# A fused attention and expert layer: PSUM banks, loop form and place of the output projection changed

## The chip, the cores and the metric

The kernel runs on one core of a Trainium2 chip. The metric is the device time of one execution in microseconds. Three runs of the kernel before took 1774.02, 1784.79 and 1783.15 us; the median is 1783.15 us.

## The reference

The input is `x` of 8 batches, 1024 tokens and 256 channels, all in float32. Each batch goes through two parts.

1. An attention part with 16 heads of 32 channels. Queries and keys are passed through a softmax over each head's 32 channels; keys are mixed with the key of the token before ("smear"); the scores are plain products q k, masked causally, with a decay on half of the heads, and divided by their row sums. A gate `silu(p)` multiplies the result, and `W_out` brings it back to 256 channels, followed by a layernorm.
2. An expert part. A router gives each token a weight; the 127 tokens with the largest weights of the batch are gathered, go through attention among themselves (16 heads of 16 channels, rotary positions, a mask) and through an MLP of 1024 hidden channels, and are written back. All other tokens pass by it.

```
h = _layernorm(x) * (1 + ca) + sa
x = x + ga * attention(h)                 # v, p, q, k projections; scores; W_out
h = _layernorm(x) * (1 + cb) + sb
x = x + gb * expert(h)                    # top_k, gather, attention, gelu MLP, scatter
```

## The kernel before

A batch is cut into eight **slots**, one tile of 128 tokens each (`slot_work`, t = 8 b + i). Every engine has its own program, written in order; semaphores tie them together. The attention part of a tile runs in its slot; its input layernorm runs three slots ahead, its z transposes two slots ahead, its q and k projections one slot ahead, and its output projection (`output`, L804) with the second layernorm one slot behind.

The expert part of batch b - 1 is spread over the slots of batch b. Each slot has four places, `hook(4i)` to `hook(4i+3)`, and the table `PART_AT` says which step stands in which: for example the threshold ("thr") in place 8, "place" in 9, the one-hot index in 10, the transposes of the gathered rows ("hnT") in 16, the q, k, v projection in 17, the scores in 20 and 21, `wo` in 25, `w1` in 27, the transposes of the gelu's result ("gT") in 28 and `w2` in 29. Seven batches (1 to 7) carry such a part in their slots; the last batch's expert part runs at the end.

The order of TensorE in a slot is: transposes of q (L846), smeared and transposed keys (L825), k projection of the next tile (L747 to L757, bank 1), v and p projections (banks 4 and 5; their bias waits for `ogT_ready` of the tile before), `hook(4i)`, the first half of the scores (`scores(0)`, L812), the transposes of the keys back (L866), the q projection of the next tile (bank 0), the z transposes (L740), the denominators (L797; they wait for VectorE's gating, L1507, and for GpSimd's `qz`, L587), the second half of the scores (`scores(2)`, L812), `hook(4i+1)`, the output projection of the tile before (L804), the state products U (L895), the products with the state (L902), the transposes of the gate (L789), `hook(4i+2)`, the products of the probabilities and the values (L912) and `hook(4i+3)`.

The order of VectorE is: maximum and shift of the next tile's keys (L1450, L1458), running key sums (L1483), `hook(4i)`, gating (L1507), first mask product (L1588), key sums and shift of the next tile's queries (L1462), reciprocals of the denominators (L1493), second mask product (L1604), `hook(4i+1)`, layernorm work on the output y of the tile before (L1513 to L1546), the gated output ogT (L1500) and `hook(4i+2)`.

PSUM has eight banks here. The transposed keys (L866) and U (L895) stand in bank 6, which the expert part uses too, with bank 7. So TensorE's program has `settle` (L1061): ahead of L866 and L895 it waits until the expert step that last wrote banks 6 and 7 has been read. In return, places 4i+2 and 4i+3 wait until ScalarE has copied U out (`u_ready`). ScalarE copies the transposed keys to `k_nat` (L1214).

Batches 1 to 6 are a loop of the engines (`Fori`) on all five engines; batch 0 and batch 7 are written out ahead of it and behind it. Inside the loop the counts that semaphores are compared with are held in registers (`enter_loop`, `leave_loop`).

## Time and profile before

| | |
|---|---|
| median of three runs | 1783.15 us |
| the profiled execution | 1780.96 us |
| its span, first to last instruction | 1779.2 us |
| instructions | 45220 |
| mean granted TensorE clock | 0.862 of full |
| ScalarE busy, GpSimd busy | 688.6 us (39%), 778.8 us (44%) |

The page cuts the span in 40 slices. The digit is the busy share of a slice in tenths, and PEclk the granted clock of TensorE in tenths of full speed:

```profile
PE   3399997898889998898889988899878998899245
PEclk8689998898888898789978898798989899898656
```

The first two slices are the setup, the last three or four the expert part of the last batch, which has no attention beside it. In between the eight batches follow each other. A share of busy time is an average over slots with different limits, so the rows further down look at single slots.

The instruction queue of the DMA engines moved 2.41 MB:

```profile
q8 instruction: 147, 2.41, 0.6%
```

### The profile page before, as it was taken

The page shows a single profiled execution, that of the slowest core. Times are in us where ns is not written, and L with a number is a line of the kernel's source. Part 1 is how long each engine was busy: PE and PEld are TensorE (multiplying, and loading weights), DVE is VectorE, ACT ScalarE, POOL GpSimd, SP SyncE. Part 2 cuts the span into 40 slices and gives each one's busy share as a digit, 9 for nine tenths or more (in the row PEclk, how much of TensorE's full clock was granted, in tenths as well). Part 3 has the DMA queues.
Part 4 walks back from the last instruction along what each step waited for, and adds up shares of the span by engine and source line. Part 5 has one row for each costly group of instructions (what it writes and reads, how often), then busy time and mean ns, then how long its engine had stood idle before and what let it go on. Part 6 is the DMA issues. An engine that isn't in the chain of part 4 may idle for free.

```text
span 1779.2 us, 45220 instructions
## 1 busy us (share of the span) xinstructions
PE 1491.5 (84%) x17176; PEld 1016.2 (57%) x17176; DVE 1293.0 (73%) x3389; ACT 688.6 (39%) x1311; POOL 778.8 (44%) x1125
## 2 busy tenths in 40 slices
PE   3399997898889998898889988899878998899245
PEld 1166665575557665676566665576555765566233
DVE  6579898776887679766977678876787768875421
ACT  2443453434534444343524434353534344342221
POOL 3445545534463354534554344633455244632300
PEclk8689998898888898789978898798989899898656
DMA  6000110100110010100111001100101001100000
GB/s 194 27 8 26 32 44 16 43 14 20 40 33 23 16 47 8 40 22 17 46 14 40 16 20 37 37 25 11 47 16 43 11 22 40 32 13 10 25 15 3
DMA packets 66449, 53.17 MB, mean 30 GB/s; under 512 B 32816, under 2 KB 60096, under 8 KB 66240
## 3 DMA queue, kind: packets, MB, share of 16 engines
q1 hardware_dynamic: 40992, 43.76, 7.7%
q0 software_dynamic: 25248, 6.49, 2.3%
q8 instruction: 147, 2.41, 0.6%
q14 instruction: 62, 0.51, 0.1%
HBM read 32.12 MB, written 17.87 MB: 28 GB/s over the span
## 4 chain that ended last, share of the span: by engine, by line
PE 39%; DVE 21%; issue 17%; POOL 11%; ACT 9%; DMA 1%; SPq 1%; POOLq 0%; DVEq 0%; ACTq 0%
PE ps L804 5%; PE ps L812 4%; PE ps L747 3%; PE ps L749 3%; PE ps L750 2%; PE ps L797 2%; POOL rs L550 2%; PE ps L1038 2%; PE ps L825 2%; DVE qkt L1483 2%; PE ps L1050 2%; DVE big L1648 2%; PE ps L1015 2%; PE ps L866 1%; DVE stage L1604 1%
## 5 line engine op out<-in xcount | busy, mean ns | idle before, releaser
L550 POOL TENSOR_TENSOR rs<-ve,nhalf 128x1 f32<-128x1 f32 x192 | 125.3, 653 | 373.2 <-DVE ve L1418 373.0
L747 PE MATMUL ps<-Whl,zT 128*128 128x512 f16 x512 | 206.6, 403 | 7.2 <-ACT zT L1158 7.0
L593 POOL TENSOR_TENSOR gate<-gate,rec 128x512 f32<-128x512 f32 x64 | 67.3, 1052 | 327.0 <-DVE rec L1493 326.8
L749 PE MATMUL ps<-Whl,zT 128*128 128x512 f16 x512 | 205.2, 401 | 0.0
L750 PE MATMUL ps<-Whl,zT 128*128 128x512 f16 x512 | 203.9, 398 | 0.0
L1450 DVE TENSOR_REDUCE qk_max<-ps 128x16 f32<-128x512 f32 x128 | 87.7, 685 | 148.4 <-PE ps L757 143.4
L804 PE MATMUL ps<-Wo_s,ogT 128*128 128x256 f32 x512 | 167.2, 484 | 4.0 <-DVE ogT L1500 4.0
L812 PE MATMUL ps<-qkt 32*128 32x128 f32 x2048 | 165.7, 302 | 0.1
L812 PEld LDWEIGHTS ps<-qkt 32*128 32x128 f32 x2048 | 139.4, 203 | 15.4 <-issue 12.4
L1174 ACT ACTIVATE qk_e<-qk_e,w_max 128x512 f32<-128x512 f32 x128 | 92.1, 719 | 127.4 <-DVE qk_e L1458 82.2
L804 PEld LDWEIGHTS ps<-Wo_s,ogT 128*128 128x128 f32 x512 | 120.6, 244 | 30.6 <-issue 6.9
L1164 ACT ACTIVATE z<-hbuf,z_shift,rs 128x256 f32<-128x256 f32 x64 | 38.4, 600 | 208.3 <-POOL z_shift L558 208.3
L866 PE MATMUL ps<-ident,qkt 128*128 128x128 f32 x256 | 49.5, 324 | 62.4 <-DVE GE L1662 29.2
L797 PE MATMUL ps<-blocks,qkt 128*128 128x4 f32 x512 | 72.5, 265 | 28.1 <-POOL qkt L587 22.4
L750 PEld LDWEIGHTS ps<-Whl,zT 128*128 128x128 f16 x512 | 52.5, 102 | 67.4 <-issue 12.0
L747 PEld LDWEIGHTS ps<-Whl,zT 128*128 128x128 f16 x512 | 52.0, 101 | 67.3 <-issue 30.7
L1224 ACT ACTIVATE Uc<-ps 128x128 f32<-128x128 f32 x64 | 17.3, 270 | 188.3 <-PE ps L895 188.2
L797 PEld LDWEIGHTS ps<-blocks,qkt 128*128 128x128 f32 x512 | 69.4, 211 | 32.6 <-POOL qkt L587 25.1
L587 POOL TENSOR_TENSOR qkt<-qkt 128x512 f32<-128x512 f32 x64 | 83.3, 1302 | 0.0
L1604 DVE TENSOR_TENSOR stage<-ps,mask 128x1024 f32<-128x1024 f32 x64 | 74.8, 1169 | 11.3 <-PE ps L812 11.3
L1588 DVE TENSOR_TENSOR stage<-ps,mask 128x1024 f32<-128x1024 f32 x64 | 77.7, 1214 | 4.7 <-PE ps L812 4.7
L564 POOL TENSOR_TENSOR zhl<-z,zhl 128x256 f16<-128x256 f32 x64 | 44.6, 697 | 78.5 <-ACT zhl L1168 78.5
(325 smaller groups left out, 3623.1 us busy)
## 6 DMA issues: line engine op xcount, KB each, us to landing
xt<-in_L_attn_x_dram SPq DMA_DIRECT2D x64, 128.0 KB, 2.5
out_dram<-ob SPq DMA_DIRECT2D x64, 128.0 KB, 1.7
x_rows<-x SPq DMA_DIRECT2D x64, 128.0 KB, 2.3
mod_b<-mod_rows SPq DMA_DIRECT2D x8, 640.0 KB, 4.0
mod_f<-mod_rows SPq DMA_DIRECT2D x8, 384.0 KB, 4.7
Wf<-in_L_ffn_w_dram SPq DMA_DIRECT2D x2, 1024.0 KB, 8.8
mod_a<-mod_rows SPq DMA_DIRECT2D x8, 256.0 KB, 3.5
big<-in_L_wmod_dram SPq DMA_DIRECT2D x1, 1536.0 KB
```

The lines of the kernel that those rows point to most:

```text
L550: pool.tensor_tensor(dst, src, nhalf[0:dst.shape[0], :], ALU.pow).then_inc(done, 1)
L587: pool.tensor_tensor(qz, zcum, qT, ALU.mult).then_inc(qz_ready, 1)
L747: pe.matmul(ps[:, bank, :], zT[:, i % 2, 0, c, :], Whl[:, 0, c, nn], start=(first and c == 0), stop=False)
L749: pe.matmul(ps[:, bank, :], zT[:, i % 2, 0, c, :], Whl[:, 1, c, nn], start=False, stop=False)
L750: mm = pe.matmul(ps[:, bank, :], zT[:, i % 2, 1, c, :], Whl[:, 0, c, nn], start=False, stop=(not first and c == DC - 1))
L797: mm = pe.matmul(ps[:, 5, 4 * g:4 * (g + 1)], qz[:, g, :], blocks[:], start=True, stop=True)
L804: mm = pe.matmul(ps[:, 1, 0:D], ogT[:, c, :], Wo_s[:, c, :], start=(c == 0), stop=(c == EC - 1))
L812: mm = pe.matmul(ps[:, 2 + r % 2, g * P:(g + 1) * P], ksT[q, g, :], qT[q, g, :], start=True, stop=True)
L1174: act.activation(rows, rows, ACT.Exp, scale=w_max[:, n:n + 1]).then_inc((q_exp, k_exp)[n], 1)
L1450: step(dve.tensor_reduce(qk_max[:, n, :], ps[:, n, :].rearrange("p (h d) -> p h d", d=HD), AX, ALU.max))
L1588: dve.tensor_tensor(probs[:, 0:2].rearrange("p r g i -> p r (g i)"), ps[:, 2:4, :], mask[:, 0:2].rearrange("p r g i -> p r (g i)"), ALU.mu ...
L1604: dve.tensor_tensor(probs[:, 2:4].rearrange("p r g i -> p r (g i)"), ps[:, 2:4, :], mask[:, 2:4].rearrange("p r g i -> p r (g i)"), ALU.mu ...
```

## The change

Four things are changed.

1. The transposed keys go from bank 6 to bank 1, and U goes from bank 6 to bank 0. Banks 6 and 7 are left to the expert part. `settle` and its table of readers are gone, and so is the wait for `u_ready` at places 4i+2 and 4i+3. Instead the key transposes wait until VectorE has read the next tile's k projection out of bank 1 (`k_shifted`), U waits until it has read the q projection out of bank 0 (`q_shifted`), and the q projection waits for the `u_ready` of the tile before. `w2_used` is waited for in the expert step "wbc".
2. The output projection stands in front of the second half of the scores, behind a wait for `k_nat_ready`, not behind `hook(4i+1)`.
3. Batches 1 to 6 are written out by a Python loop on all engines; register counts are gone.
4. The last tile's output projection does not wait for `w2_used`.

```diff
@@ project_q
                 pe.wait_ge(zT_ready, t + 1)
                 after(pe, q_shifted, t)
+                after(pe, u_ready, t - 1)
@@ output
-            def output(t, keys):
+            def output(t):
                 pe.wait_ge(ogT_ready, t + 1)
-                pe.wait_ge(k_shifted, keys)
@@ slot_work of TensorE
                 scores(0).then_inc(scores_a, 1)
 
-                if i > 0:
-                    if not first:
-                        settle(b - 1, 4 * i)
-                elif not first:
-                    pe.wait_ge(s["w2_used"], b)
-                after(pe, u_ready, t)
+                pe.wait_ge(k_shifted, t + 2 if more else t + 1)
                 for g in range(G):
-                    mm = pe.transpose(ps[:, 6, g * P:(g + 1) * P], ksT[:, g, :], ident[:])
+                    mm = pe.transpose(ps[:, 1, g * P:(g + 1) * P], ksT[:, g, :], ident[:])
...
                 denominators(t)
+                pe.wait_ge(k_nat_ready, t + 1)
+                if tail:
+                    output(t - 1)
                 pe.wait_ge(probs_a, t + 1)
                 scores(2).then_inc(scores_b, 1)
-                pe.wait_ge(k_nat_ready, t + 1)
                 hook(4 * i + 1)
-                if tail:
-                    output(t - 1, t + 2 if more else t + 1)
-                if not first:
-                    settle(b - 1, 4 * i + 1)
...
-                pe.wait_ge(k_nat_ready, t + 1)
+                pe.wait_ge(q_shifted, t + 2 if more else t + 1)
...
-                        mm = pe.matmul(ps[q, 6, g * HD:(g + 1) * HD], k_nat[:, g, q], val, start=True, stop=True)
+                        mm = pe.matmul(ps[q, 0, g * HD:(g + 1) * HD], k_nat[:, g, q], val, start=True, stop=True)
@@ ffn of TensorE
                 if part == "wbc":
+                    pe.wait_ge(s["w2_used"], b + 1)
                     pe.wait_ge(s["wf_ready"], b + 1)
@@ batch of TensorE
-                    if h % 4 > 1:
-                        pe.wait_ge(u_ready, b * NT + h // 4 + 1)
...
-            with pe.Fori(1, B - 1) as b:
+            for b in range(1, B - 1):
                 batch(b, False, False)
             batch(B - 1, False, True)
-            pe.wait_ge(s["w2_used"], B)
-            output(B * NT - 1, B * NT)
+            output(B * NT - 1)
```

ScalarE reads the keys from bank 1 (L1214) and U from bank 0 (L1224), and the loops of the other four engines change as TensorE's does.

How the queue of TensorE reads around the key transposes of slot 4, before. `ident,hn` is the expert step "hnT", `ps<-qkt` with 8 rows the first half of the scores, `ident,qkt` the key transposes:

```order
L957 MATMUL ps<-ident,hn 128x127 [waits hn_ready]
L957 MATMUL ps<-ident,hn 128x127
L812 MATMUL ps<-qkt 128x128 [waits qT_ready,ks_ready]
L812 MATMUL ps<-qkt 128x128 x7
L866 MATMUL ps<-ident,qkt 128x128 [waits u_ready,hnT_ready]
L866 MATMUL ps<-ident,qkt 128x128 x3
L747 MATMUL ps<-Whl,zT 128x512 [waits q_shifted,zT_ready]
```

and now:

```order
L930 MATMUL ps<-ident,hn 128x127 [waits hn_ready]
L930 MATMUL ps<-ident,hn 128x127
L791 MATMUL ps<-qkt 128x128 [waits qT_ready,ks_ready]
L791 MATMUL ps<-qkt 128x128 x7
L840 MATMUL ps<-ident,qkt 128x128 [waits k_shifted]
L840 MATMUL ps<-ident,qkt 128x128 x3
L726 MATMUL ps<-Whl,zT 128x512 [waits u_ready,q_shifted,zT_ready]
```

The order is the same. The key transposes no longer name `hnT_ready`, which ScalarE gives after reading bank 6; they name `k_shifted` of VectorE, and the q projection behind them names `u_ready` too.

The queue of TensorE in slot 5 from the denominators (`blocks,qkt`) on, before. `ps<-qkfT` is the expert step "scores1", `Wo_s,ogT` the output projection, `v_dec,k_nat` the products U:

```order
L797 MATMUL ps<-blocks,qkt 128x4 [waits gate_ready,qz_ready]
L797 MATMUL ps<-blocks,qkt 128x4 x3
L812 MATMUL ps<-qkt 128x128 [waits probs_a]
L812 MATMUL ps<-qkt 128x128 x7
L981 MATMUL ps<-qkfT 127x127 [waits s_used,k_nat_ready]
L981 MATMUL ps<-qkfT 127x127 x7
L804 MATMUL ps<-Wo_s,ogT 128x256 [waits k_shifted,ogT_ready]
L804 MATMUL ps<-Wo_s,ogT 128x256 x3
L1068 REGISTER_ALU
L895 MATMUL ps<-v_dec,k_nat 32x32 [waits k_nat_ready,state_ready,v_ready,qd_ready,vd_ready,zT_ready,s_used]
```

and now:

```order
L777 MATMUL ps<-blocks,qkt 128x4 [waits gate_ready,qz_ready]
L777 MATMUL ps<-blocks,qkt 128x4 x3
L783 MATMUL ps<-Wo_s,ogT 128x256 [waits ogT_ready,k_nat_ready]
L783 MATMUL ps<-Wo_s,ogT 128x256 x3
L791 MATMUL ps<-qkt 128x128 [waits probs_a]
L791 MATMUL ps<-qkt 128x128 x7
L954 MATMUL ps<-qkfT 127x127 [waits s_used]
L954 MATMUL ps<-qkfT 127x127 x7
L867 MATMUL ps<-v_dec,k_nat 32x32 [waits q_shifted,v_ready,state_ready,vd_ready,qd_ready,zT_ready]
```

The output projection has moved up past the expert step and past the second half of the scores, and the wait for `k_nat_ready` has moved up with it. U follows the expert step directly, waits for `q_shifted` and no longer for `s_used`.

## Rows read from the trace of the kernel before

**Rows 1.** The page, part 1: busy us, share of the span, instructions

```profile
PE 1491.5 (84%) x17176; PEld 1016.2 (57%) x17176; DVE 1293.0 (73%) x3389; ACT 688.6 (39%) x1311; POOL 778.8 (44%) x1125
```

**Rows 2.** Windows: length, busy us (instructions) of each engine, clock, DMA share, GB/s

```profile
sum 222.34, PE 197.92 PEld 133.94 DVE 144.55 ACT 93.85 POOL 104.88; mean PE 39.58 PEld 26.79 DVE 28.91 ACT 18.77 POOL 20.98
...
813.61:856.37 42.76, 38.27 (x466) 26.00 (x464) 28.61 (x71) 18.65 (x31) 20.88 (x28) 0.96 0.08 21
1427.96:1469.94 41.98, 38.94 (x465) 26.42 (x463) 28.90 (x71) 18.14 (x31) 20.85 (x28) 0.96 0.08 21
651.59:813.61 162.02, 145.69 (x1683) 100.63 (x1680) 128.51 (x346) 65.00 (x128) 73.07 (x106) 0.85 0.11 29
1469.94:1629.23 159.29, 140.88 (x1679) 96.53 (x1676) 123.43 (x326) 62.49 (x123) 70.98 (x100) 0.89 0.09 26
```

**Rows 3.** Waits of TensorE for L866: us in total, times, longest

```profile
PE ps L866 <- DVE GE L1662: 29.2, 7, 4.2
PE ps L866 <- ACT hnT L1238: 15.5, 7, 2.2
PE ps L866 <- ACT qkfT L1238: 8.8, 6, 1.5
PE ps L866 <- ACT mrowT L1238: 5.9, 7, 1.1
PE ps L866 <- DVE big L1765: 2.5, 6, 0.4
```

**Rows 4.** Timeline, slot 1: start, us, engine, line, operation, out<-in, count

```profile
665.41 1.99 PE L804 MATMUL ps<-Wo_s,ogT 128*128 128x256 f32 x8
665.86 1.16 DVE L1604 TENSOR_TENSOR stage<-ps,mask 128x1024 f32<-128x1024 f32 x1
```

**Rows 5.** Timeline, slot 2; in brackets idle time before it and its releaser

```profile
685.91 0.68 DVE L1507 SCALAR_TENSOR_TENSOR gate<-tanh_p,ps 128x512 f32<-128x512 f32 x1
686.05 1.12 PE L866 MATMUL ps<-ident,qkt 128*128 128x128 f32 x4 [4.18 <-DVE GE L1662]
690.08 0.69 DVE L1450 TENSOR_REDUCE qk_max<-ps 128x16 f32<-128x512 f32 x1 [1.77 <-PE ps L757]
692.68 1.16 DVE L1604 TENSOR_TENSOR stage<-ps,mask 128x1024 f32<-128x1024 f32 x1
```

**Rows 6.** Timeline, slot 3 and the denominators of slot 4

```profile
714.66 1.87 PE L797 MATMUL ps<-blocks,qkt 128*128 128x4 f32 x8 [3.31 <-POOL qkt L587]
716.46 2.08 PE L812 MATMUL ps<-qkt 32*128 32x128 f32 x16
718.59 1.23 DVE L1604 TENSOR_TENSOR stage<-ps,mask 128x1024 f32<-128x1024 f32 x1 [1.76 <-PE ps L812]
722.29 0.43 DVE L1513 BATCH_NORM_STATS2 bn<-ps 128x6 f32<-128x256 f32 x1 [1.73 <-PE ps L804]
740.47 1.84 PE L797 MATMUL ps<-blocks,qkt 128*128 128x4 f32 x8 [0.90 <-DVE gate L1507]
```

**Rows 7.** Timeline, slot 5: second half of the scores and the copy of the keys

```profile
769.90 1.16 PE L812 MATMUL ps<-qkt 32*128 32x128 f32 x16
770.31 0.57 ACT L1214 ACTIVATE k_nat<-ps 128x512 f32<-128x512 f32 x1
```

**Rows 8.** Timeline, slot 6: from the result of `wo` to the next expert step

```profile
804.73 0.42 DVE L1779 TENSOR_TENSOR y<-ps,hs 127x256 f32<-127x256 f32 x1 [0.24 <-PE ps L1026]
806.48 0.81 DVE L1787 TENSOR_SCALAR hn<-y,frs 127x256 f32<-127x256 f32 x1 [0.67 <-POOL frs L550]
808.75 0.38 PE L1032 MATMUL ps<-ident,hn 127*128 127x127 f32 x2
```

**Rows 9.** Timeline: first TensorE row after a loop edge; a bias in straight code

```profile
839.35 0.67 PE L846 MATMUL ps<-ident,qk_e 128*128 128x128 f32 x4 [3.02 <-issue]
1454.49 0.39 PE L757 MATMUL ps<-bias,ones_bf 32*128 32x512 bf16 x2 [0.50 <-DVE ogT L1500]
```

More of the change, by code:

```diff
@@ L27, in counted @@
 def counted(eng, sem):
-    at = {"n": 0, "batch": None, "first": 0, "per": 0, "start": 0}
-    def value():
-        if at["batch"] is None:
-            return at["n"]
-        return (at["batch"] - at["first"]) * at["per"] + at["n"]
+    at = {"n": 0}
     def step(ins):
@@ L47, in link @@
         sync()
-    return link, step, sync, at
-def enter_loop(at, batch, first, per):
-    at["batch"], at["first"], at["per"], at["start"] = batch, first, per, at["n"]
-def leave_loop(at, batches):
-    steps = at["n"] - at["start"]
-    assert steps == at["per"], f"{steps} steps in a batch, {at['per']} stated"
-    at["n"] = at["start"] + steps * batches
-    at["batch"] = None
+    return link, step, sync
 def fourth(b, i):
@@ L689, in _ @@
             batch(0, True, False)
-            with pool.Fori(1, B - 1) as b:
-                enter_loop(at, b, 1, POOL_LINKS)
+            for b in range(1, B - 1):
                 batch(b, False, False)
-            leave_loop(at, B - 2)
             batch(B - 1, False, True)
```

50 lines of the change are left out of this document (12 added, 38 removed).

## The prediction

> **What bounds the kernel now.** I read the page first: TensorE is busy 84% of the span and VectorE 73%, so neither alone is the bound [rows 1]; the granted TensorE clock is 0.85 to 0.96 of full in long stretches [rows 2]. A batch has eight slots (one tile of 128 tokens each). From the third to the seventh batch they have the same shape, so I read one batch (634 to 839 us) slot by slot in the timeline, TensorE and VectorE beside each other, asking in each slot whose work runs without a gap.
>
> - Slots 0, 5, 6 and 7 are TensorE's: its queue has almost no gaps.
> - In slots 1 and 2 VectorE is the one without gaps: it ranks the tokens of the expert part there.
> - In slot 3 both wait for GpSimd, which issues gathers: TensorE 3.31 us in front of the denominators [rows 6].
> - Slot 4 begins as VectorE's: the denominators wait for its gating, 0.90 us [rows 6].
>
> The list of waits then gives what the change aims at: the transposes of the keys (L866) wait for readers of the expert part's results, 29.2 + 15.5 + 8.8 + 5.9 + 2.5 = 61.9 us in all [rows 3]. That is 3.5% of the time. The question is whether TensorE, let go earlier, meets another wait in the same slot.
>
> **The change, part by part, per batch with an expert part (seven of them).**
>
> *Own banks.* L866 no longer waits for the expert part; it waits for `k_shifted` instead, and the U products (L895) for `q_shifted`. Both are written by VectorE ahead of the gating and ahead of the second mask product, so I cost the two new waits at nothing in TensorE's slots; where VectorE is behind, TensorE would wait for its gating a little later anyway. What the freed 8.8 us a batch (61.9 / 7) is worth depends on what comes next on TensorE: the q projection, the z transposes (about 2 us), then the denominators, which need the gating. In slot 2 the gating starts at 685.91 and runs 0.68 [rows 5]; TensorE stands from 681.9 to 686.05 in front of the transposes [rows 5], would now do them at once, and would wait at the denominators until 686.6. VectorE gains only its own wait for the q projection, 1.77 us [rows 5]. In slot 4 the denominators already wait for the gating [rows 6], so 2.2 us of freed time becomes 2.2 us of waiting there. In slot 5 (0.4) and slot 7 (1.5) the time is really free.
>
> *The output projection in front of the second scores.* It takes 1.99 us at the full clock [rows 4]. At the lower one it takes 3.7 us: from the end of the scores, when VectorE starts its mask product (718.59), to the statistics of y (722.29) [rows 6]. TensorE does the same work in another order. VectorE does not: its second mask product needs the scores and now starts later by the projection, less what slack it had.
>
> (a) Slots 0 to 2. In slot 1 the scores end at 665.41 and the mask product starts at 665.86 [rows 4]: slack 0.45, so VectorE comes 1.5 us later, in the stretch where it is the bound. In slot 2 it gains the 1.77 us, and the mask product at 692.68 [rows 5] can start earlier if the scores are there: denominators from 686.6 (half of 1.87), projection 2.0, scores (half of 2.08) give 690.6 at the full clock [rows 4, 6], and 1.87 + 3.7 + 2.08 give 694.3 at the lower. Together between a gain of 1.8 and a loss of 2.5; I take a loss of 0.5, nearer the middle, because both clock cases are as likely.
>
> (b) Slots 3 and 4. The denominators start at 714.66, freed by GpSimd, whose time does not change, and take 1.87 us; the scores follow at 716.46 and take 2.08, all at the lower clock [rows 6]. With the projection between them the mask product starts at 718.6 + 3.7. VectorE's wait for y, 1.73 us, falls away [rows 6]. So it comes 2.0 us late, and has only short gaps from there to the gating of slot 4, for which the denominators wait. Bounds: 0 (a gap takes it up) and 3.7. I take a loss of 2.0.
>
> (c) Slots 4 and 6. The projection used to stand between an expert matmul and the next expert step and hid VectorE's work. In slot 6 VectorE reads the result of `wo` at 804.73 and the next step on TensorE starts at 808.75 [rows 8]: 4.0 us, of which U, state and gate transposes are 2.0. VectorE and GpSimd need 2.6 us, to 807.29. So 0.6 us of new waiting, and I take 0.2 for the rope step of slot 4: together 0.8, between 0 and 2.
>
> (d) Slot 5. The projection also waits for `k_nat`, which ScalarE writes at 770.31, for 0.57 us, behind eight exponentials; the second scores start at 769.90 now [rows 7]. The projection in front of them can start at 770.9, 1.0 us later than the scores do now, and the freed 0.4 changes nothing in that: a loss of 1.0, between 0 and 1.5.
>
> (e) Slot 7 to slot 0. `w2` comes 2.0 us later for the projection and 1.5 us earlier for the freed wait. VectorE and GpSimd (the scatter) hang on it, and ogT behind them; where no loop edge lies between, TensorE already waits 0.50 us for ogT in the bias of the next slot [rows 9]. So the freed 1.5 is not paid out and the 0.5 is charged: a loss of 0.5, between a gain of 1.5 and a loss of 2.
>
> Sum: 0.5 + 2.0 + 0.8 + 1.0 + 0.5 = 4.8 us a batch, 7 batches: 33.6 us lost. The first batch has no expert part; there the projection goes forward too, but ogT is ready before the next bias needs it, and I cost it at nothing.
>
> *Batches written out.* There are six loop bodies and five taken branches. At each TensorE shows a gap with no releaser, 3.02 us at 839.35 [rows 9]. The gap is partly cover for ogT, so I compare slot 7 and slot 0 together: 222.3 us over the five edges, 44.5 each (three of them 42.8), against 42.0 where the loop ends and straight code follows [rows 2]. That is 2.5 each, 12.5 in all. Bounds: 0.8 x 5 = 4 and 3.0 x 5 = 15.
>
> On such a gap the Trainium skill ("Runtime: NRT & Kernel Launch", Instruction fetch mechanics) says that fetch runs ahead only in a straight line and that a taken branch to a page not held must wait for it. By that rule alone the whole gap would be won, an estimate of 15 us. The trace agrees on the gap and not on its worth, since slot 7 and slot 0 are only 0.8 us shorter in straight code than over three of the five edges [rows 2].
>
> Slots 1 to 6 take 162.0 us in three batches that repeat each other, with clock 0.85, and 159.3 in the last, straight one, with 0.89 [rows 2]. The change will break that repetition; I take half of 3 x 2.7, 4 us gained, between 0 and 8.
>
> Against the profiled execution's 1780.96 us: + 33.6 - 12.5 - 4 = 1798. The median of the three runs is 2.2 us above that execution, so 1800.
>
> **The rivals.**
>
> *B, the delays are absorbed.* For it: in slots 5 to 7 VectorE has waits for TensorE that could take them up. Against: the run from slot 3's mask product to slot 4's gating has only short gaps. Then only the written-out batches and slot 5's and 7's own small gains count: 1783 - 16.5 = 1767, up to 1783.
>
> *C, faster: TensorE is the bound also where I put VectorE.* The place is the wait of L866 in slots 2 and 4, the price 61.9 us plus 16.5: 1705 if all is paid, about 1740 if half is. It decides this way if the denominators (L797) then start earlier than before. For it: 84% busy. Against: the gating that releases them [rows 5, 6].
>
> *D, slower still: the clock.* In slot 2 TensorE, with the projection behind it, stands until the expert part's one-hot rows are written. In this trace a gap of 4.2 us in the same slot is followed by matmuls at 1.2 GHz (128 x 128 transposes of 1.12 us a group [rows 5]). Between 0.89 and 0.85 of clock slots 1 to 6 differ by 2.7 us [rows 2]; another 0.05 would be 3.4 us a batch, 24 us over seven: 1824.
>
> The Trainium skill ("TensorE: Matmul & The Clock Gate", Why this matters for your kernels) warns against idle gaps between bursts of matmuls for that reason. By that rule D would be the likeliest. The trace bears it out only in part, since the clock also falls in slots 5 and 6 without a gap.
>
> *That straight code costs more than the loop* has little for it: the first and the last batch are straight code already, and the last takes no longer per slot.
>
> **The numbers.** The forecast (A, 1785 to 1815) has 0.45, B 0.25, C 0.17, D 0.13. A difference of 1% (18 us) is about what a measurement tells from none. Faster by over 1% is below 1765: C and a quarter of B, 0.23. Slower by over 1% is above 1801: D and a little under half of A, 0.34. Within 1%: 0.43. The range for 8 in 10 runs from the upper half of C to D, 1745 to 1828.
>
> **What would show it.** Right: the key transposes without a wait for the expert part, the denominators of slots 2 and 4 waiting as long or longer for the gating; VectorE waiting for the second scores in most slots, where it now seldom waits; TensorE waiting for `k_nat` in slot 5 and for the second norm's rows in slot 6; slot 4 longer by about 2 us; no gaps of 3 us at the batch edges. Wrong: slots 2 and 4 shorter by 2 us or more, or VectorE's new waits without an effect on the next slot's start. A granted clock far from 0.86 would move the time by more than any single term here: between its two levels the projections alone change by 1.8 us a slot.

## The result and the profile after

The changed kernel takes **1794.78 us** (median; 1788.45 to 1801.89) where the kernel before, on the same chip, takes 1783.15 us (1765.67 to 1787.63). The ratio is 1.0082 with a 95% interval of 1.0050 to 1.0114: slower by 12 us, clear of noise and still within the 1% that the prediction gave 0.43. The forecast was 1800 us.

The page of the changed kernel: its busy times, and the group of VectorE's instructions with the longest waiting.

```profile
PE 1475.7 (82%) x17176; PEld 997.6 (56%) x17176; DVE 1290.7 (72%) x3389; ACT 682.5 (38%) x1311; POOL 780.9 (44%) x1125
...
L1550 DVE TENSOR_TENSOR stage<-ps,mask 128x1024 f32<-128x1024 f32 x64 | 78.2, 1222 | 101.4 <-PE ps L791 101.4
```

The instructions are the same in number as in [rows 1], and TensorE is even busy 16 us less (1475.7 against 1491.5), in a span that is 10.7 us longer (1789.9 against 1779.2). So the lost time is idle time of TensorE. L1550 is the second mask product: VectorE now waits 101.4 us for the second half of the scores (L791), over 62 of its 64 tiles. The same instruction waited 11.3 us in 8 tiles in the kernel before:

```profile
L1604 DVE TENSOR_TENSOR stage<-ps,mask 128x1024 f32<-128x1024 f32 x64 | 74.8, 1169 | 11.3 <-PE ps L812 11.3
```

Where the time lies is read in windows that begin at the first q transpose of a batch: the first batch, the six middle batches, and slots 0 to 6 of the last. Columns: from:to, length, busy us (instructions) of PE, PEld, DVE, ACT, POOL, granted clock, DMA share, GB/s. The kernel before:

```profile
80.20:228.79 148.59, 142.96 (x1945) 93.62 (x1945) 120.20 (x302) 58.04 (x110) 74.57 (x113) 0.92 0.06 20
228.79:1450.61 1221.82, 1095.40 (x12863) 752.35 (x12859) 940.96 (x2495) 501.14 (x948) 562.61 (x796) 0.88 0.10 28
1450.61:1629.23 178.62, 158.63 (x1867) 107.78 (x1864) 138.49 (x362) 69.52 (x137) 81.94 (x118) 0.89 0.10 26
```

The changed kernel:

```profile
80.07:233.91 153.84, 144.31 (x1945) 94.65 (x1945) 119.94 (x297) 56.90 (x110) 74.88 (x113) 0.91 0.06 19
233.91:1455.57 1221.66, 1078.33 (x12862) 734.52 (x12859) 938.49 (x2499) 496.23 (x948) 562.14 (x797) 0.91 0.10 27
1455.57:1639.60 184.03, 159.87 (x1868) 107.55 (x1865) 138.97 (x363) 69.44 (x137) 83.06 (x117) 0.90 0.10 25
```

The six middle batches take the same time in both. The first takes 5.3 us more and the last 5.4 more. Within the middle six TensorE's idle time (length less busy) rose from 126.4 to 143.3 us, and its busy time fell by 17.1 at a granted clock of 0.91 instead of 0.88. That the middle comes out even is therefore no sign that nothing happened there.

The waits of TensorE in the changed kernel: line that waits, what it waited for, us in total, times, longest.

```profile
PE ps L777 <- DVE gate L1453: 34.7, 14, 3.9
...
PE ps L970 <- ACT big L1230: 28.0, 8, 3.6
...
PE ps L726 <- DVE t L1467: 16.1, 7, 2.3
PE ps L777 <- POOL qkt L568: 14.7, 17, 2.0
PE ps L736 <- DVE ogT L1446: 14.4, 8, 2.2
...
PE ps L783 <- ACT k_nat L1164: 8.6, 7, 1.2
...
PE ps L840 <- DVE qk_e L1404: 1.4, 6, 0.2
```

The 61.9 us of [rows 3] are gone: the key transposes (L840) wait 1.4 us in all. In their place the denominators (L777) wait for the gating, and other lines wait 2 to 4 us at a time. The transposes of the expert part's probabilities (L970) stand at the top of those that the prediction did not name. L726 is another: the k projection of the next tile waits until VectorE, which is later now, has scaled the output y out of bank 1, 2.3 us at a time in slot 2.

In the timeline of one middle batch (1046.6 to 1251.0) the places are these:

```profile
1102.87 1.64 PE L777 MATMUL ps<-blocks,qkt 128*128 128x4 f32 x8 [2.02 <-DVE gate L1453]
...
1104.37 3.76 PE L783 MATMUL ps<-Wo_s,ogT 128*128 128x256 f32 x8
1108.06 2.08 PE L791 MATMUL ps<-qkt 32*128 32x128 f32 x16
...
1110.19 1.23 DVE L1550 TENSOR_TENSOR stage<-ps,mask 128x1024 f32<-128x1024 f32 x1 [3.15 <-PE ps L791]
...
1156.39 1.84 PE L777 MATMUL ps<-blocks,qkt 128*128 128x4 f32 x8 [3.89 <-DVE gate L1453]
...
1186.33 1.99 PE L783 MATMUL ps<-Wo_s,ogT 128*128 128x256 f32 x8 [1.23 <-ACT k_nat L1164]
...
1198.33 1.74 PE L970 MATMUL ps<-ident,big 127*127 127x127 f32 x8 [3.60 <-ACT big L1230]
...
1224.86 0.43 PE L1005 MATMUL ps<-ident,hn 127*128 127x127 f32 x2 [1.20 <-DVE hn L1733]
```

Slot 2 begins at 1085.08. Its denominators at 1102.87 wait 2.02 us for the gating, the projection behind them (L783) takes 3.76 us at the lower of TensorE's two clock levels, the scores 2.08, and VectorE, which is the bound of this slot, stands 3.15 us before it can start its mask product at 1110.19. Slot 4 (from 1140.26) has the 3.89 us in front of the denominators, slot 5 the 1.23 us for `k_nat` and the 3.60 us at the probabilities, slot 6 the 1.20 us for the second norm's rows.

### The profile page after: what moved, and what is told of

It is laid out like the page before. It is cut to its first block, busy times and chain, and to the rows that moved or that the text cites. A ratio compares the mean times of both kernels' runs of the same rounds, so it can differ in the third digit from the quotient of the medians.

```text
span 1789.9 us, 43358 instructions
## 1 busy us (share of the span) xinstructions
PE 1475.7 (82%) x17176; PEld 997.6 (56%) x17176; DVE 1290.7 (72%) x3389; ACT 682.5 (38%) x1311; POOL 780.9 (44%) x1125
## 4 chain that ended last, share of the span: by engine, by line
PE 39%; DVE 22%; POOL 17%; issue 13%; ACT 6%; DMA 1%; SPq 1%; POOLq 0%; DVEq 0%; ACTq 0%
PE ps L783 8%; PE ps L791 5%; POOL rs L531 3%; PE ps L777 3%; PE ps L726 3%; PE ps L728 3%; PE ps L729 3%; DVE stage L1550 2%; DVE big L1594 2%; PE ps L1011 2%; ACT big L1224 2%; DVE qkt L1429 2%; PE ps L1023 2%; PE ps L804 2%; POOL qkt L568 2%
## 5 line engine op out<-in xcount | busy, mean ns | idle before, releaser
L726 PE MATMUL ps<-Whl,zT 128*128 128x512 f16 x512 | 207.7, 406 | 23.1 <-DVE t L1467 16.1
L783 PE MATMUL ps<-Wo_s,ogT 128*128 128x256 f32 x512 | 157.4, 461 | 14.1 <-ACT k_nat L1164 8.6
L791 PE MATMUL ps<-qkt 32*128 32x128 f32 x2048 | 157.8, 291 | 0.0
L791 PEld LDWEIGHTS ps<-qkt 32*128 32x128 f32 x2048 | 132.7, 194 | 39.3 <-issue 37.5
L1550 DVE TENSOR_TENSOR stage<-ps,mask 128x1024 f32<-128x1024 f32 x64 | 78.2, 1222 | 101.4 <-PE ps L791 101.4
L783 PEld LDWEIGHTS ps<-Wo_s,ogT 128*128 128x128 f32 x512 | 112.2, 230 | 31.9 <-ACT k_nat L1164 9.2
L777 PE MATMUL ps<-blocks,qkt 128*128 128x4 f32 x512 | 72.9, 266 | 49.7 <-DVE gate L1453 34.7
L777 PEld LDWEIGHTS ps<-blocks,qkt 128*128 128x128 f32 x512 | 69.4, 210 | 56.1 <-POOL qkt L568 31.1
L726 PEld LDWEIGHTS ps<-Whl,zT 128*128 128x128 f16 x512 | 51.7, 101 | 85.9 <-issue 51.2
L804 PE MATMUL ps<-stage,qk_e 128*32 128x128 f32 x2048 | 78.6, 301 | 0.0
L884 PE MATMUL ps<-stage,v 128*32 128x128 f32 x2048 | 76.0, 294 | 3.1 <-DVE stage L1550 3.1
```

The source lines that it names most:

```text
L726: pe.matmul(ps[:, bank, :], zT[:, i % 2, 0, c, :], Whl[:, 0, c, nn], start=(first and c == 0), stop=False)
L777: mm = pe.matmul(ps[:, 5, 4 * g:4 * (g + 1)], qz[:, g, :], blocks[:], start=True, stop=True)
L783: mm = pe.matmul(ps[:, 1, 0:D], ogT[:, c, :], Wo_s[:, c, :], start=(c == 0), stop=(c == EC - 1))
L791: mm = pe.matmul(ps[:, 2 + r % 2, g * P:(g + 1) * P], ksT[q, g, :], qT[q, g, :], start=True, stop=True)
L804: mm = pe.matmul(ps[q, 3, g * P:(g + 1) * P], key_columns(i % 2, slice(0, P), r, g), smear_mix[:, 4 * g + r, :], start=(g == 0), stop=True ...
L1550: dve.tensor_tensor(probs[:, 2:4].rearrange("p r g i -> p r (g i)"), ps[:, 2:4, :], mask[:, 2:4].rearrange("p r g i -> p r (g i)"), ALU.mu ...
```

## The experiments

Each kernel was timed in five rounds beside the kernel before, whose medians in the four groups of runs were 1780.98, 1781.14, 1782.11 and 1782.16 us. Every ratio is against that.

### The three parts alone

**Only the batches written out** (the kernel before with its `Fori` over the middle batches as a Python loop):

```diff
-            with pe.Fori(1, B - 1) as b:
+            for b in range(1, B - 1):
                 batch(b, False, False)
```

> Only the written-out batches; banks, waits and the place of the output projection as before. Theory P (the projection in front of the second scores is what costs, the other two parts gain): 12 to 16 us faster than before, about 1769, from 2.5 us at each of five loop edges and a little of the repeated batches; no gap of 3 us without a releaser at the batch edges, VectorE's second mask product waiting as seldom as before. Rival N (straight code gains nothing, since slot 0 then waits for ogT and the scatter): within 4 us of before. Rival F (straight code costs fetch time): slower than before by 5 us or more.

Measured: 1767.26 us, ratio 0.9925 (0.9896 to 0.9954), 13.7 us gained. Slot 7 of the middle batches falls from 25.64 to 22.97 us in the mean and slot 0 rises from 17.81 to 18.90, 1.6 us for the two together; slots 1 to 6 give another 0.7. That is inside the 12 to 16 us expected, and both rivals are out.

**Only the own banks** (loops and order kept):

```diff
-                if i > 0:
-                    if not first:
-                        settle(b - 1, 4 * i)
-                elif not first:
-                    pe.wait_ge(s["w2_used"], b)
-                after(pe, u_ready, t)
+                pe.wait_ge(k_shifted, t + 2 if more else t + 1)
...
-                    mm = pe.transpose(ps[:, 6, g * P:(g + 1) * P], ksT[:, g, :], ident[:])
+                    mm = pe.transpose(ps[:, 1, g * P:(g + 1) * P], ksT[:, g, :], ident[:])
...
-                        mm = pe.matmul(ps[q, 6, g * HD:(g + 1) * HD], k_nat[:, g, q], val, start=True, stop=True)
+                        mm = pe.matmul(ps[q, 0, g * HD:(g + 1) * HD], k_nat[:, g, q], val, start=True, stop=True)
```

> Only the banks: key transposes in bank 1, U in bank 0, no settle, loops kept, the output projection in its old place behind the expert step. Theory P: the key transposes no longer wait (61.9 us of waits gone) but only slots 2, 5 and 7 pay some of it out: 10 to 20 us faster, about 1768. Theory C, as in the prediction's rival (TensorE is the bound): 30 us faster or more. Rival Q (the new waits for VectorE's k and q shifts cost what the change loses): slower than before, 1790 or more.

Measured: 1749.88 us, ratio 0.9835 (0.9804 to 0.9866), 31 us gained: the size of theory C, not the 10 to 20 us of theory P. Its waits of TensorE show where the other half of the 61.9 us went (here the denominators are L798):

```profile
PE ps L798 <- DVE gate L1499: 34.2, 13, 3.9
PE ps L798 <- POOL qkt L587: 25.7, 18, 3.6
```

In the kernel before, the same two waits of the denominators were these:

```profile
PE ps L797 <- POOL qkt L587: 22.4, 14, 3.3
...
PE ps L797 <- DVE gate L1507: 5.6, 8, 1.3
```

The denominators took over 28.6 us of waiting for the gating and 3.3 us for the key sums. 61.9 - 28.6 - 3.3 = 30.0 us, and 31 were gained. So the freed wait was paid out by half. Other waits changed by up to 5.4 us either way and are left out of this sum; TensorE's idle time in the six middle batches fell by 28.5 us.

**Only the output projection in front of the second scores** (banks, `settle` and loops kept; its wait for `k_nat` moves with it):

```diff
                 denominators(t)
+                pe.wait_ge(k_nat_ready, t + 1)
+                if tail:
+                    output(t - 1, t + 2 if more else t + 1)
                 pe.wait_ge(probs_a, t + 1)
                 scores(2).then_inc(scores_b, 1)
-                pe.wait_ge(k_nat_ready, t + 1)
                 hook(4 * i + 1)
-                if tail:
-                    output(t - 1, t + 2 if more else t + 1)
```

> Only the output projection moved in front of the second scores; settle, banks and loops as before. Theory P: VectorE's second mask product then waits some 1.5 us in nearly every slot, and the batches become 5 to 7 us longer, the first one included: 35 to 50 us slower than before, about 1825. Rival Q (the move costs nothing, TensorE does the same work in another order): within 5 us of before.

Measured: 1860.71 us, ratio 1.0448 (1.0403 to 1.0494), 80 us lost, where 35 to 50 were expected. In its list of waits the second mask product stands for 109.7 us, and the key transposes, which still wait for the expert part, for nearly what they did (27.9 us for `GE`, against 29.2 in [rows 3]):

```profile
DVE stage L1604 <- PE ps L812: 109.7, 58, 5.1
```

One wait is new here and has no counterpart in the changed kernel: with bank 6 shared, the products U (L895) follow the expert step directly and wait 35.9 us in all for the reader of its result, where the projection used to stand between the two.

### Two parts together

**Own banks and batches written out, the projection in its old place.** This is the changed kernel with one part undone:

```diff
                 denominators(t)
-                pe.wait_ge(k_nat_ready, t + 1)
-                if tail:
-                    output(t - 1)
                 pe.wait_ge(probs_a, t + 1)
                 scores(2).then_inc(scores_b, 1)
+                pe.wait_ge(k_nat_ready, t + 1)
                 hook(4 * i + 1)
+                if tail:
+                    output(t - 1, t + 2 if more else t + 1)
```

> The change without its third part: own banks and batches written out, the output projection in its old place behind the expert step. Theory P: both gains together, 25 to 35 us faster than before, about 1753, so 40 us faster than the changed kernel. Rival Q: slower than before or within 5 us of the changed kernel's 1795.

Measured: 1734.93 us, ratio 0.9742 (0.9712 to 0.9773), 46 us gained, where 25 to 35 were expected; 31 and 13.7 add up to 44.7. The same three windows of this kernel:

```profile
80.77:226.42 145.65, 139.94 (x1944) 91.64 (x1945) 120.31 (x302) 58.07 (x110) 74.56 (x113) 0.95 0.06 20
226.42:1408.58 1182.16, 1096.17 (x12862) 756.94 (x12859) 941.17 (x2495) 496.67 (x948) 561.20 (x796) 0.89 0.10 28
1408.58:1585.69 177.11, 163.85 (x1867) 111.85 (x1864) 138.79 (x362) 69.22 (x137) 81.95 (x118) 0.87 0.10 26
```

The changed kernel is 60 us above this one. In the middle batches the projection's move adds 57.3 us of idle time to TensorE (86.0 to 143.3) and takes 17.8 us off its busy time, 39.5 net.

**Own banks and the projection forward, in loops:** the changed kernel with the loops back.

```diff
-            for b in range(1, B - 1):
+            with pe.Fori(1, B - 1) as b:
                 batch(b, False, False)
```

> The change without its written-out batches: own banks and the projection in front of the second scores, loops kept. Theory P, with the parts as measured so far (own banks 31 us, written out 14 to 15 us gained, so the projection's move costs 60 us on top of own banks): the parts add, so 1795 + 14 = 1809 or so, 25 to 32 us slower than before. Rival I (the move costs what it costs only in straight code, where VectorE loses the loop edges to catch up): within 5 us of 1795.

Measured: 1813.58 us, ratio 1.0189 (1.0150 to 1.0227). That is close to the 1809 us that adding the parts gives, and the rival (1795) is out. Writing out the batches is worth 18.8 us here (1813.58 - 1794.78), against 13.7 alone and 15 with own banks; the runs don't tell the three apart. The projection's move costs 63.7 us beside the own banks in loops (1813.58 - 1749.88) and 80 without them.

### Why does the move cost 60 us?

There were two theories. One (the place): VectorE's mask product comes later by the projection, so the cost goes if the scores go first again, or if VectorE has other work to do in the wait. The other (the cover): the projection stood between an expert matmul and the next expert step and hid the other engines' work there.

**The projection directly behind the second scores**, still ahead of the expert step:

```diff
                 scores(2).then_inc(scores_b, 1)
                 pe.wait_ge(k_nat_ready, t + 1)
-                hook(4 * i + 1)
                 if tail:
                     output(t - 1, t + 2 if more else t + 1)
+                hook(4 * i + 1)
```

(against own banks and batches written out)

> Own banks, batches written out, and the projection directly behind the second scores, in front of the expert step at 4i+1. The scores are not delayed and the projection needs no earlier k_nat, but the expert step loses the projection as cover for VectorE's answer. Theory P (the late second scores are what costs): as fast as the kernel with the projection behind the expert step, 1735, or up to 10 us faster, since VectorE gets y sooner. Rival L (the lost cover in slots 4, 5 and 6 is what costs): 20 us or more slower than 1735.

Measured: 1764.85 us, ratio 0.9912 (0.9878 to 0.9946), 30 us above 1734.93, as the rival said. The scores are as early as with the projection in its old place (the second mask product waits 7.8 us in all, there 13.1), and still the kernel loses 30 us, half as much as by the move in front of the scores. Its waits of TensorE:

```profile
PE ps L991 <- ACT big L1270: 28.0, 8, 3.6
...
PE ps L932 <- DVE onehot L1668: 18.9, 8, 4.1
...
PE ps L755 <- DVE ogT L1486: 16.5, 10, 2.2
```

and two of them with the projection in its old place:

```profile
PE ps L932 <- DVE onehot L1668: 8.7, 4, 4.1
...
PE ps L991 <- ACT big L1270: 5.7, 8, 2.8
```

The probabilities' transposes (L991) went from 5.7 us in all to 28.0, 3.6 us at a time, exactly as in the changed kernel. The one-hot products (L932) went from 8.7 to 18.9 and the bias for `ogT` from 8.6 to 16.5. That is lost cover, and none of it needs the scores to be late. It isn't paid in full: in the six middle batches TensorE's idle time is 46.2 us longer and its busy time 22.5 us shorter, 23.7 net.

**VectorE's work on y put in front of the second mask product** of the changed kernel, so that it does something in the new wait. In the code the mask product and `hook(4i+1)` move behind that work:

```diff
-                dve.wait_ge(scores_b, t + 1)
-                after(dve, sums_ready, t)
-                dve.tensor_tensor(probs[:, 2:4].rearrange("p r g i -> p r (g i)"), ps[:, 2:4, :],
-                                  mask[:, 2:4].rearrange("p r g i -> p r (g i)"), ALU.mult).then_inc(probs_b, 1)
-                hook(4 * i + 1)
...
+                dve.wait_ge(scores_b, t + 1)
+                after(dve, sums_ready, t)
+                dve.tensor_tensor(probs[:, 2:4].rearrange("p r g i -> p r (g i)"), ps[:, 2:4, :],
+                                  mask[:, 2:4].rearrange("p r g i -> p r (g i)"), ALU.mult).then_inc(probs_b, 1)
+                hook(4 * i + 1)
```

> The changed kernel with VectorE's order altered: the statistics and first scaling of y (L1513 to L1521), which are ready early there, stand in front of the second mask product and fill the wait for the second scores. Theory P (VectorE's wait for the second scores costs): most of the loss comes back, 30 us or more faster than the changed kernel, about 1760. Rival L (lost cover, and the earlier wait for k_nat): within 10 us of the changed kernel's 1795.

Measured: 1819.68 us, ratio 1.0223 (1.0186 to 1.0259), 25 us slower than the changed kernel instead of faster. The wait of the mask product is gone from the list, and instead TensorE waits for the mask product's result, and VectorE for GpSimd in the middle of the work on y:

```profile
PE ps L905 <- DVE stage L1602: 17.0, 20, 1.8
...
DVE x L1521 <- POOL rs L550: 47.8, 22, 5.2
```

The work on y is itself a chain that goes over GpSimd, so it fills no wait: it holds up the mask product by waits of its own. Neither theory had expected that, and so this kernel does not decide between them.

### In which slots?

Three kernels put the projection forward only in a part of the slots, all on top of own banks and batches written out. The edit is one condition, here for the first of them:

```diff
+                ahead = first
+                if ahead:
+                    pe.wait_ge(k_nat_ready, t + 1)
+                if tail and ahead:
+                    output(t - 1, t + 2 if more else t + 1)
                 pe.wait_ge(probs_a, t + 1)
                 scores(2).then_inc(scores_b, 1)
...
-                if tail:
+                if tail and not ahead:
                     output(t - 1, t + 2 if more else t + 1)
```

The first batch alone:

> Own banks and batches written out; the projection in front of the second scores in the first batch alone, which has no expert steps, and in its old place in the other seven. The prediction cost the move at nothing in the first batch. Theory P (late second scores cost where VectorE has no slack, expert steps or not): 5 to 8 us slower than 1735. The prediction's step, and rival L: within 2 us of 1735.

Measured: 1750.22 us, ratio 0.9821 (0.9781 to 0.9861), 15.3 us above 1734.93, where the place theory had said 5 to 8 and the prediction nothing. The first window of this kernel:

```profile
80.10:236.70 156.60, 147.03 (x1945) 96.59 (x1945) 119.94 (x297) 56.92 (x110) 74.89 (x113) 0.90 0.06 19
```

Against 145.65 us with the projection in its old place that is 11.0 us more: 7.1 of them are busy time at a clock of 0.90 instead of 0.95, and 3.9 idle time. The middle batches, whose program is the same, take 4.8 us more too, which I can put down to no step. The first batch also varies without a change of its order: in the seven kernels with own banks and the projection in its old place there it takes 143.2 to 148.4 us, in the three with the same program and the projection forward 153.8 to 156.6. So the cost is real, and its size is known to about 5 us.

Slots 0, 1 and 3 of the other batches (`ahead = not first and i in (0, 1, 3)`):

> Own banks and batches written out (1735 us). The projection stands in front of the second scores only in slots 0, 1 and 3 of the seven batches with an expert part, where no expert step of TensorE follows the second scores: nothing is moved there but the projection against the second scores, and no cover is lost. Theory S (late second scores cost by themselves): 12 us or more slower than 1735, at or above 1747. Theory L (what costs is the expert step in slots 2, 4, 5, 6 and 7, which comes later and loses its cover): within 5 us of 1735.

Measured: 1740.60 us, ratio 0.9781 (0.9745 to 0.9816), 5.7 us above 1734.93, not the 12 or more of the place theory. It may be nothing: the interval of 1734.93 reaches to 0.9773, so the two overlap.

Slots 2, 4, 5, 6 and 7 of the other batches:

> The complement: the projection in front of the second scores only in slots 2, 4, 5, 6 and 7 of those seven batches. The move cost 60 us in all slots and 15 in the first batch, so 45 are in the two kernels together. Theory L: 40 us or more slower than 1735, about 1778. Theory S: the cost goes by the number of slots, 5 of 8, so 25 to 30 us slower, about 1763.

Measured: 1762.03 us, ratio 0.9900 (0.9871 to 0.9929), 27.1 us above, the size that the place theory gave and not the 40 or more of the cover theory. Its waits name the same expert steps:

```profile
PE ps L997 <- ACT big L1276: 27.9, 8, 3.6
...
PE ps L938 <- DVE onehot L1674: 26.0, 8, 4.1
```

The three parts are 15.3 + 5.7 + 27.1 = 48.1 us, the whole 59.9. The missing 11.8 us may belong to the parts together; no run here divides it, and part of it may be scatter, since each of the four medians is known to some 0.3%, 5 us.

So neither theory holds alone. Lost cover costs where the scores are not late (30 us with the projection behind them), and late scores cost where no expert step is moved (the first batch). In slots 2, 4, 5, 6 and 7 both happen, and how the 27.1 us divide there is not shown.

### A place where the projection fills a wait

With own banks the denominators of slot 4 wait 3.89 us for the gating. So in slot 4 of batches 1 to 7 it goes in front of the denominators, and stays in its old place elsewhere:

```diff
+                early = not first and i == 4
+                if early:
+                    pe.wait_ge(k_nat_ready, t + 1)
+                    output(t - 1, t + 2 if more else t + 1)
                 denominators(t)
...
-                if tail:
+                if tail and not early:
                     output(t - 1, t + 2 if more else t + 1)
```

(where it was early, the old wait for `k_nat` is left out too)

> Own banks and batches written out. In slot 4 of seven batches the projection stands in front of the denominators, where TensorE stands idle for 3.9 us until VectorE has the gating; elsewhere in its old place. If idle TensorE time is what a moved projection has to meet: the projection's 1.9 to 3.7 us are hidden and the expert step and U behind it come as much earlier, 10 to 20 us faster than 1735 over seven batches. Rival: slot 4 is bound by the expert step's answer or by VectorE afterwards: within 5 us of 1735.

Measured: 1711.54 us, ratio 0.9584 (0.9537 to 0.9632), 23.4 us below 1734.93. The same in slots 3 and 4 (`i in (3, 4)`):

> As the kernel with the projection in front of the denominators in slot 4 (1711.5 us), and in slot 3 too, where TensorE waits 1.4 us for GpSimd's product of key sums and queries. Theory G (a projection moved into an idle stretch of TensorE is paid out in full, up to the length of the stretch): the 1.4 us of seven batches, 5 to 10 us faster, about 1704. Rival: the rest of the projection, 0.5 us at the full clock and 2.3 us at the lower, makes the second scores late there, as in the changed kernel: within 3 us of 1711.5 or slower.

Measured: **1690.33 us**, ratio 0.9486 (0.9456 to 0.9516): 104 us faster than the changed kernel and 92 faster than the kernel before. It gained twice to four times what was expected of the second slot (21.2 against 5 to 10 us).

More than half of these 21.2 us lies in a slot in which nothing was moved. The six middle batches are 20.0 us shorter than with slot 4 alone (1145.29 against 1165.28): slot 0 gives 12.0 of them, slot 4 4.9, slot 3 3.6. Slot 0 of the same batch, with slot 4 alone, and with slots 3 and 4:

```profile
998.85:1019.63 20.78, 19.22 (x192) 12.54 (x188) 15.47 (x41) 7.03 (x14) 10.93 (x18) 0.84 0.11 28
987.00:1004.77 17.77, 16.11 (x193) 10.23 (x189) 15.03 (x37) 7.03 (x14) 10.78 (x18) 1.00 0.12 32
```

TensorE's idle time is nearly the same (1.6 and 1.7 us), and the granted clock is 0.84 and 1.00. With slot 4 alone, slot 0 takes 20.6 to 20.8 us in four of the six batches; with slots 3 and 4 it takes at most 17.8 in every one. The kernel with slot 4 alone can be as fast, too: one of its six executions took 1690.81 us at a clock of 0.894, the others 1700 to 1716 at 0.878 to 0.887. Why slot 0 keeps the higher level is not shown.

What the filling does in its own slot is in the timeline. Slot 4 with the projection in its old place:

```profile
1117.98 1.84 PE L796 MATMUL ps<-blocks,qkt 128*128 128x4 f32 x8 [3.89 <-DVE gate L1493]
...
1119.75 2.08 PE L811 MATMUL ps<-qkt 32*128 32x128 f32 x16
1121.76 3.78 PE L956 MATMUL ps<-Wf_qkv,hnT 128*127 128x512 f32 x4
1125.33 1.91 PE L959 MATMUL ps<-Wf_qkv,hnT 128*127 128x256 f32 x4
1127.04 2.08 PE L803 MATMUL ps<-Wo_s,ogT 128*128 128x256 f32 x8
```

and with the projection in front of the denominators in slots 3 and 4:

```profile
1086.07 1.95 PE L803 MATMUL ps<-Wo_s,ogT 128*128 128x256 f32 x8
...
1089.31 1.03 PE L796 MATMUL ps<-blocks,qkt 128*128 128x4 f32 x8 [1.29 <-DVE gate L1498]
1090.35 1.47 PE L811 MATMUL ps<-qkt 32*128 32x128 f32 x16
1091.75 3.32 PE L961 MATMUL ps<-Wf_qkv,hnT 128*127 128x512 f32 x4
1094.91 1.03 PE L964 MATMUL ps<-Wf_qkv,hnT 128*127 128x256 f32 x4
```

From the start of the denominators to the end of the second expert matmul 9.3 us become 6.6, on top of the 2 us that the projection no longer takes behind them. This batch is the slowest of the first kernel: in its other five the stretch takes 7.8 to 8.1 us; in the second kernel it takes 6.6 in all six. After a gap of 3.89 us the denominators take 1.84 us (1.2 GHz); after one of 1.29 they take 1.03 (2.4 GHz), and the scores 1.47 instead of 2.08. The six middle batches:

```profile
224.03:1369.32 1145.29, 1060.69 (x12862) 727.93 (x12858) 943.13 (x2495) 493.38 (x948) 560.79 (x796) 0.92 0.11 29
```

Length fell by 36.9 us against 1182.16, and 35.5 of it is busy time of TensorE (1096.17 to 1060.69). Its idle time is 84.6 instead of 86.0, but that is a sum of opposite changes. Slot 4 is 3.1 us shorter in the mean, and 2.7 of that is idle time: the projection fills the gap. Idle time opens in slot 3, 1.4 us (the gate transposes there now wait 2.29 us for GpSimd), and in slot 5, 0.8 us. The busy time falls mostly elsewhere: 2.3 us in slot 3, 1.5 in slot 0, 1.3 in slot 5, and 0.4 in slot 4. In the sum what was gained is clock, 0.92 against 0.89, and the same work in fewer microseconds.

For an overview, the six middle batches of each kernel, by the same windows (idle is length less busy time of TensorE):

| kernel | length us | TensorE idle us | clock |
|---|---|---|---|
| before | 1221.8 | 126.4 | 0.88 |
| written out | 1208.3 | 117.0 | 0.89 |
| own banks | 1195.1 | 97.9 | 0.89 |
| projection forward | 1300.2 | 177.2 | 0.86 |
| own banks, written out | 1182.2 | 86.0 | 0.89 |
| the same, projection behind the scores | 1205.9 | 132.2 | 0.92 |
| the changed kernel | 1221.7 | 143.3 | 0.91 |
| projection filling slots 3 and 4 | 1145.3 | 84.6 | 0.92 |

## Why the prediction came out, and which of its steps did not

The total was 5 us off, and the signs it announced are in the trace; but two of its large terms were mis-sized in opposite directions, and the first batch, costed at nothing, makes 7.3 of the 25.3 us between the spans of the changed kernel and of the one with only the batches written out. The seven batches that were charged 33.6 us show 18.2. That the total came so close is in part luck.

*Own banks, costed as mostly not paid out.* The two new waits cost next to nothing (1.4 us in all at the key transposes, none at U), and the wait of slot 4 did turn into waiting for the gating. But "mostly" failed in size: 30 of 61.9 us were paid out. With own banks alone slot 2 is 1.4 us shorter in the mean of the six middle batches, slot 1 1.1, slot 7 1.7, slots 0 and 5 0.5 each, and slot 4 0.8 longer. The free time that the prediction read is close to that: up to 1.77 us in slot 2, 0.4 in slot 5, 1.5 in slot 7. Two steps failed. Term (e) set the 1.5 us of slot 7 down as not paid out, and they are. And slot 1 is in no term: its key transposes waited until ScalarE had read the expert step "wbc" out of banks 6 and 7 (`mrowT`, 5.9 us in seven batches [rows 3]), and that time is paid out in full. Why slot 0 is shorter was not tested.

*The projection forward.* The prediction charged terms (a) to (e), 33.6 us, for banks and projection together. By the kernel with only the batches written out, the two together cost 1794.8 - 1767.3 = 27.5 us. The projection alone costs 60 on top of the banks. So a sum that came close was the difference of two numbers, 60 and 31, which it had not separated; that they nearly cancel here was not foreseen. Term by term, the mean slot of the middle batches against that kernel:

| term | charged | found |
|---|---|---|
| (a) slots 1 and 2 | 0.5 with slot 0 | +2.7 |
| (b) slots 3 and 4, with 0.2 of (c) | 2.2 | -1.2 |
| (d) slot 5 | 1.0 | +1.3 |
| (c) slot 6 | 0.6 | 0.0 |
| (e) slots 7 and 0 | 0.5 | -0.6 |
| a batch | 4.8 | 2.2 |

Six of these make 13.4 us; the last batch adds 4.8 (184.0 against 179.2 in slots 0 to 6), which makes the 18.2 us of the seven; the first adds 7.3.

*(a) and (b)* name the right mechanism in the wrong slot. The forecast let VectorE lose in slot 3; it loses in slot 2, where the 3.15 us wait of the mask product stands, with the projection at the lower clock between denominators and scores. The bounds of (a) had this case (3.7 us of projection, "1.87 + 3.7 + 2.08"), and the middle was taken instead. Slot 3 then gets it back: it is 2.8 us shorter. The sum of both is 1.5 where 2.7 was charged, but each lies outside its own bounds: 2.7 against a loss of at most 2.5, and -1.2 against at least 0. *(d)* was right in time and in part in cause: the wait for `k_nat` is 1.23 us, 1.0 was charged. The same slot has a wait it did not see, 3.60 us of the probabilities' transposes for ScalarE. *(c)*: the wait for the second norm's rows came, 1.20 us instead of 0.6, and slot 6 is no longer for it. The rope step of slot 4 waits 0.26, for 0.2 charged. Term (c) had looked for lost cover in two places, slots 4 and 6, and term (e) for the lateness of `ogT` in slot 0, charged at 0.5. The kernel with the projection behind the scores shows lost cover in both, and above all at the probabilities in slot 5, which no term has, and at the one-hot step in slot 2, which only rival D names. There it is worth 30 us in all, against the 0.8 of (c) in each of seven batches. That is the largest thing the prediction missed. That it makes up half of the 60 us in the changed kernel too is argued from the same 28.0 us at the probabilities, not shown.

*The first batch, costed at nothing.* `ogT` was ready, as it said, but the projection also stands in front of scores that VectorE waits for, and the clock of the batch falls. In the changed kernel the first batch is 5.3 us longer than before and 7.3 longer than with only the batches written out; with the projection moved there alone it is 11.0 us longer, and the whole kernel 15.3.

*Batches written out, 12.5, and the broken repetition, 4.* Together 16.5, measured 13.7 alone. In the six middle batches slots 7 and 0 give 1.6 us each time, 9.5 in all, and slots 1 to 6 give 0.7, 4.0 in all: the first term was somewhat too large, the second the right size, though that it comes from the broken repetition was not tested. On the gap itself the trace agrees with the Trainium skill ("Runtime: NRT & Kernel Launch", Instruction fetch mechanics), by which a taken branch to a page not held must wait for its fetch: in loops the first q transposes wait 16.0 us with no releaser, in straight code that row is gone. The kernels with written-out batches are 13.7, 15 and 18.8 us faster in the three pairs, about the whole gap; in the first pair slots 7 and 0, where the gap lies, give 9.5 of it in the middle batches.

*The rivals.* B (absorbed, 1767) and C (1705 to 1740) are ruled out for the changed kernel as a whole, yet C is what the banks do by themselves: 61.9 "if half is paid" is what happened, and its 1740 for banks and written-out batches is 5 us from the 1734.93 measured. It failed here only because the projection's move took more than it gave. D (a colder clock) is wrong in sign for the middle batches, 0.91 against 0.88, though slot 2 is at 0.76 in their mean where it was at 0.84, and in this batch at 0.70:

```profile
1085.08:1120.77 35.69, 29.19 (x278) 20.09 (x274) 29.75 (x90) 9.42 (x20) 12.38 (x21) 0.70 0.03 8
```

(the changed kernel's window of that slot). The rule behind D, that idle gaps between bursts of matmuls should be avoided (the Trainium skill, "TensorE: Matmul & The Clock Gate", Why this matters for your kernels), is borne out right behind the gap of slot 4: where 3.89 us went down to 1.29, the denominators took 1.03 us instead of 1.84. It does not order whole slots: slot 4 as a whole is at 0.88 with the gap and without it, and slot 3 went from 0.79 to 0.85 while its idle time rose from 2.4 to 3.8 us. A clock 0.03 higher did not make the changed kernel faster, since its idle time grew by as much as its busy time fell.

**What stays open:** the 11.8 us that the projection's move costs over its three parts; how its cost divides between late scores and lost cover in the slots with an expert step; how the 15.3 us of the kernel with the first batch alone come about, beyond the 7.1 and 3.9 read in that batch's window; why first batches with the same order differ by up to 5 us (143.2 to 148.4); and why slot 0 is at the full clock in some batches and kernels and not in others.

## What to carry to other kernels

When a wait is taken away, follow what stands behind it until the next wait, and say slot by slot how much of it is paid; here it was half. A ready group of matmuls is worth most inside a gap of its own engine, and costs most in front of something that another engine waits for, or when taken from between a matmul and the step that needs its result: the same 2 us of work cost 60 us when it was moved in front of the scores in every slot, and gained 45 when it was moved into gaps in two slots of seven batches, though 9 of the 45 lie in slot 0, where only the clock differs. Judge a change in parts, because a sum near zero can hide a part worth keeping.

## What the runs showed that was not expected

- In the sum the clock carried more than the waits did. Filling two gaps of 2 to 4 us a batch left TensorE's idle time as it was (84.6 against 86.0 us) and took 35.5 us off its busy time, most of it in slots other than the one with the longest gap. A slot whose program is unchanged can gain or lose 3 us by the clock alone.
- A more idle TensorE can have the higher mean clock: the changed kernel has 143.3 us of idle time and 0.91, the one with own banks and written-out batches 86.0 and 0.89. The mean clock alone ranks neither.
- Writing out the batches gained 13.7, 15 and 18.8 us beside three different orders: no less with own banks or with the projection forward than alone.
